# Layer-norm statistics taken one stage earlier, and the identity loaded there

## The chip, the core and the metric

The kernel runs on one core of a Trainium2 chip, as one program that carries a two-layer decoder from end to end. Its engines are TensorE (PE; its weight loads are PEld), VectorE (DVE), ScalarE (ACT), GpSimd (POOL) and SyncE (SP), which issues most transfers. The metric is the device time of the whole program in microseconds.

## The reference, cut to what matters

The activations are x, 8 x 256 tokens of 512 channels in float32. Six residual sublayers follow one another, each on a layer norm of x. The last two are the channel attention (the cross attention of the second layer, over channels, with the context as keys and values) and a mixture of 16 experts with two per token and one shared expert.

```
x = x + _L1_xattn_ref(_layernorm(x, axis=-1), ctx_2048, ctx_2048)
x = x + _L1_ffn_ref(_layernorm(x, axis=-1), L1_ffn_gate_w, ...)

def _layernorm(x, axis=-1, eps=1e-05):
    m = jnp.mean(x, axis=axis, keepdims=True)
    v = jnp.var(x, axis=axis, keepdims=True)
    return (x - m) / jnp.sqrt(v + eps)
```

The mean and the variance in the last line's layer norm are those of the sum that the line before it leaves behind, token by token.

## The kernel before, in words

The tokens lie in 16 tiles of 128 tokens (partitions) by 512 channels. Stages follow one another: a gated recurrence, a cross attention, the first mixture ("moe0", 8 experts), a self attention, the channel attention and the second mixture ("moe1", 16 experts). Both mixtures are one function, `moe`; a few `if`s tell them apart. Each stage is one block of five instruction streams, one per engine, each in the order in which the code is written; semaphores alone tie them together. All engines meet at a barrier between stages. The tile x of the last two stages, the sums of the residual path, stays in SBUF from one to the next.

`channel_attend` goes over 8 blocks of 256 tokens, two tiles each. A step of VectorE (L1709 on) takes the four row maxima of the next block's scores (L1692), normalizes the block after that (L1679 to L1686: bn_stats, bn_aggr, a wait for the deviation that GpSimd computes at L1731 and L1733, the normalization), scales the values (L1705), and adds the finished output to x (L1716). TensorE does the scores of the next block (L1644) and the output of this one (L1655). SP loads x, the context and its transpose, two blocks ahead.

`moe` begins with the layer norm and the router. Its 16 tiles are taken in four lots of four. For a lot, VectorE takes statistics (`statistics`, L2204 and L2207), GpSimd makes the deviation out of them (L2368, L2370), VectorE normalizes into one of two buffers (`normalize`, L2216), TensorE transposes (L1996), ScalarE copies the transpose out of PSUM (L2125) and issues a store of the normalized rows to DRAM (L2130), out of which the experts gather their tokens later. The buffers are used in turn, so that lots 2 and 3 wait for the stores of lots 0 and 1:

```
def normalize(i):
    s = i % 2
    dve.wait_ge(rstd_done, i + 1)
    if i > 1:
        dve.wait_ge(xnT_full, LOT * (i - 1))
        dve.wait_ge(xn_stored[s], 16 * (i // 2))
```

VectorE's order is the statistics of lots 0 and 1, the normalization of lot 0, the statistics of lot 2, the normalization of lot 1, and so on. TensorE puts the scores of a lot against the router (L2007) between the transposes of the next, folds them (L2015), and after the last lot VectorE picks two experts per token, from L2235 on, while TensorE starts on the shared expert (L2038). Then come ranks, tables, gathers, and the expert tiles one by one.

SP issues in a fixed order: in the mixture the identity (L1924), the fold table, the router's weights once VectorE has set their tile to zero, six small tables, and in the second mixture a store of 256 KB and the weights of the shared expert and of experts 0 and 1 (L1903 to L1908). In the first mixture it waits for the stores of the normalized rows before it loads weights. TensorE waits for the first three of these before its first transpose.

Of the kernel before, what the change touches and what calls it, by code (L numbers as in the profile page):

```python
# [1560 lines left out]
def channel_attend(nc, x_in, ctx_in, ctx_t, x):  # L1561
# [6 lines left out]
    with Stage(nc, "cattn") as st:  # L1568
# [12 lines left out]
        rstd = st.sb("rstd", [P, 2, CC])  # L1581
        s_ps = st.ps("s_ps", [P, DC, D])
# [10 lines left out]
        added = st.sem("added")  # L1593
        x_view = x_in.rearrange("(b c p) d -> b p c d", p=P, c=CC)
# [14 lines left out]
        with nc.Block() as block:  # L1609
            @block.sync  # L1610
            def _(sp):
# [17 lines left out]
                for s in range(2):  # L1629
                    load(s, s)  # L1630
                    load_src(s, s)
                lookahead_pairs(sp, B, step, 2)

# [41 lines left out]
            def _(dve):  # L1675
# [32 lines left out]
                def step(n, s):  # L1708
                    if more(n, 1):  # L1709
                        maxima(n + 1, 1 - s)  # L1710
                        if more(n, 2):
                            normalize(n + 2, s)
                        scale_values(n + 1, 1 - s)
                    for t in range(CC):
                        dve.wait_ge(o_full, 2 * CC + CC * n + t + 1)
                        nc.vector.tensor_tensor(x_of(n)[:, t], x_of(n)[:, t], o_ps[:, t], ALU.add).then_inc(added, 1)  # L1716

                dve.sem_inc(added, CC)
# [8 lines left out]
            @block.gpsimd  # L1727
            def _(pool):
                def step(n, s):
                    pool.wait_ge(aggr_done, CC * (n + 1))  # L1730
                    nc.gpsimd.tensor_tensor(var_eps[:], mean_var[:, s, :, 1], eps[:], ALU.add).then_inc(eps_added, 1)  # L1731
                    pool.wait_ge(eps_added, n + 1)
                    nc.gpsimd.tensor_tensor(rstd[:, s], var_eps[:], minus_half[:], ALU.pow).then_inc(rstd_done, 1)  # L1733

                pool.wait_ge(consts, 2)
                lookahead_pairs(pool, B, step, 0)
# [21 lines left out]
def moe(nc, name, order, x, x_here, router_w, bias, w_gate, w_up, w_down, shared, consts, xn_rows, rows, prefetch=None, by_slot=None):  # L1758
# [24 lines left out]
    with Stage(nc, name) as st:  # L1783
# [25 lines left out]
        tri, ones, ident = (st.sb(n, [P, P]) for n in ("tri", "ones", "ident"))  # L1809
# [111 lines left out]
        with nc.Block() as block:  # L1921
            @block.sync
            def _(sp):
                sp.dma_start(ident[:], IDENT).then_inc(router_loaded, 16)  # L1924
# [63 lines left out]
            def _(pe):  # L1988
# [30 lines left out]
                pe.wait_ge(router_loaded, 16 * 3)  # L2019
# [153 lines left out]
            def _(dve):  # L2173
# [14 lines left out]

                nc.vector.memset(minus_half[:], -0.5).then_inc(const_set, 1)
                nc.vector.memset(eps[:], EPS).then_inc(const_set, 1)  # L2190
                nc.vector.memset(rw[:], 0.0).then_inc(rw_zeroed, 1)
                nc.vector.memset(carry[:], 1.0).then_inc(carry_set, 1)
                dve.wait_ge(carry_set, 1)
                nc.vector.memset(carry[:, :, 0], 0.0).then_inc(carry_set, 1)
# [24 lines left out]
                statistics(0)  # L2219
                for i in range(LOTS):  # L2220
                    if i + 1 < LOTS:
                        statistics(i + 1)
                    normalize(i)
# [139 lines left out]
            def _(pool):  # L2363

                pool.wait_ge(const_set, 2)
                for i in range(LOTS):
# [75 lines left out]
def build(nc, a, out):  # L2442
# [13 lines left out]
    def mixture(name, order, x, x_here, bias, shared, rows, prefetch=None, by_slot=None):  # L2456
# [5 lines left out]
            scratch(f"{name}_xn", [N, D]), rows, prefetch, by_slot)  # L2462
# [17 lines left out]
    with Stage(nc, "x5") as st:  # L2480
        x5 = st.sb("x", [P, NT * D])
        channel_attend(nc, x4, a["ctx"], a["ctx_t"], x5)
        mixture("moe1", "g p", x5, None, a["moe1_bias"], tuple(a[f"moe1_{n}"] for n in ("s_gate", "s_up", "s_down")), out)
# [72 lines left out]
```

## Time and profile before

| | |
|---|---|
| median of 3 runs | 2004.28 us (2003.43 to 2004.74) |
| the profiled execution | 2004.9 us, span 2003.1 us |
| busy: PE, DVE, ACT, POOL | 88%, 49%, 32%, 23% of the span |
| mean granted TensorE clock | 0.937 of full speed |
| channel attention | about 1349 to 1470 us of the span |
| second mixture up to its routing | about 1471 to 1506 us |
| its shared expert and tables, then its expert tiles | 1507 to 1642, then to the end |

The busy shares are means over stages with different limits; what holds a stage back is read from that stage's rows. The time of the profiled execution is 1.8 us more than its span, the time around the first and the last instruction.

### The profile page before, as it was taken

What the parts mean: (1) busy time and instruction counts of PE and PEld (TensorE: products, weight loads), DVE (VectorE), ACT (ScalarE), POOL (GpSimd) and SP (SyncE); (2) the same over time, 40 slices, a digit from 0 to 9 for tenths busy, and PEclk for the clock granted to TensorE, in tenths of its full rate; (3) what the DMA queues carried; (4) which work ended last, traced back from release to release, by engine and by line L of the source; (5) the groups of instructions that cost most, each with busy time, mean ns of one, the idle gap of its engine ahead of it and who ended that gap; (6) DMA issues with size and microseconds to landing.
All of it is one profiled execution on the core that took longest, in us unless ns stands there. A gap on an engine that the chain in (4) does not pass through costs nothing. (4 is left out here: it accounts for less than half of the span.)

```text
span 2003.1 us, 38234 instructions
## 1 busy us (share of the span) xinstructions
PE 1766.4 (88%) x13196; PEld 1097.2 (55%) x13196; DVE 978.2 (49%) x1885; ACT 649.6 (32%) x1181; POOL 457.0 (23%) x566
## 2 busy tenths in 40 slices
PE   5994858999999935799979999978979999999987
PEld 4882431222222224688857767743444458888876
DVE  5567978888888553122235555526654211111111
ACT  3561432777777822222211111102221012222211
POOL 1001224244443513310022221100011112333342
PEclk9996985999999966899989999989989999999999
DMA  3014898488888347843121111004251036485652
GB/s 129 15 38 152 287 290 157 91 134 131 131 132 145 49 121 251 265 152 110 42 64 43 47 47 32 27 26 149 94 187 60 21 109 196 105 238 150 156 131 37
DMA packets 141281, 237.39 MB, mean 119 GB/s; under 512 B 24640, under 2 KB 70648, under 8 KB 140464
## 3 DMA queue, kind: packets, MB, share of 16 engines
q1 hardware_dynamic: 102720, 167.38, 32.5%
q0 software_dynamic: 18784, 43.40, 9.5%
q10 hardware_dynamic: 19696, 25.60, 3.6%
q8 instruction: 41, 0.67, 0.1%
q14 instruction: 40, 0.33, 0.1%
HBM read 166.04 MB, written 69.63 MB: 118 GB/s over the span
## 5 line engine op out<-in xcount | busy, mean ns | idle before, releaser
L2088 PEld LDWEIGHTS moe_gu_ps<-moe_xsT,moe_wgu 128*128 128x128 f32 (+1 forms) x3104 | 360.6, 188 | 44.5 <-issue 43.3
L2088 PE MATMUL moe_gu_ps<-moe_xsT,moe_wgu 128*128 128x128 f32 (+1 forms) x3104 | 363.5, 277 | 4.7 <-issue 4.0
L1070 DVE TENSOR_REDUCE xatt_neg_max<-xatt_s_ps 128x1 f32<-128x512 f32 x512 | 318.6, 684 | 50.6 <-PE xatt_s_ps L996 50.3
L1146 ACT ACTIVATE xatt_probs<-xatt_s_ps 128x1024 f32<-128x1024 f32 x256 | 251.1, 1020 | 94.0 <-PE xatt_s_ps L1013 93.8
L2096 PE MATMUL moe_y_ps<-moe_wd,moe_act_t 128*128 128x512 f32 (+1 forms) x388 | 183.3, 604 | 16.6 <-DVE moe_act_t L2336 16.6
L2336 DVE TENSOR_TENSOR moe_act_t<-moe_gate,moe_gu_ps 128x128 f32<-128x128 f32 (+1 forms) x194 | 55.4, 287 | 278.6 <-ACT moe_gate L2163 278.6
L2163 ACT ACTIVATE moe_gate<-moe_gu_ps 128x128 f32<-128x128 f32 (+1 forms) x194 | 53.7, 277 | 402.2 <-PE moe_gu_ps L2088 402.2
L2387 POOL DMA_INDIRECT moe_ring<-moe_xn,moe_slot_token x92 | 88.8, 965 | 193.1 <-ACT moe_xs L2152 65.4
L996 PE MATMUL xatt_s_ps<-xatt_k,xatt_q 102*128 102x512 bf16 x320 | 110.4, 386 | 1.5 <-DVE xatt_neg_max L1070 0.5
L2096 PEld LDWEIGHTS moe_y_ps<-moe_wd,moe_act_t 128*128 128x128 f32 (+1 forms) x388 | 68.9, 194 | 74.8 <-issue 39.7
L996 PE MATMUL xatt_s_ps<-stacks_k,stacks_q 102*128 102x512 bf16 x192 | 76.3, 440 | 26.9 <-DMA xatt_ident<-in_ident 24.6
L1013 PE MATMUL xatt_s_ps<-xatt_q,xatt_k 105*128 105x512 bf16 x320 | 94.6, 379 | 0.8 <-ACT xatt_probs L1146 0.2
L2400 POOL DMA_INDIRECT out<-moe_y,moe_slot_row x32 | 50.8, 1587 | 176.3 <-DVE moe_y L2344 99.4
L2344 DVE TENSOR_SCALAR moe_y<-moe_y_ps,moe_slot_weight 128x512 f32 x40 | 30.0, 751 | 119.0 <-PE moe_y_ps L2096 101.3
L2038 PE MATMUL moe_gu_ps<-moe_ring,moe_wgu 128*128 128x512 f32 (+1 forms) x192 | 85.7, 606 | 1.2 <-ACTq L2137 1.2
L1005 PE MATMUL xatt_out_ps<-xatt_probs,xatt_v 128*32 128x512 f32 x640 | 85.2, 604 | 0.7 <-ACT xatt_probs L1146 0.7
L996 PEld LDWEIGHTS xatt_s_ps<-xatt_k,xatt_q 102*128 102x128 bf16 x320 | 25.0, 97 | 98.2 <-DVE xatt_neg_max L1070 64.7
L1389 PE MATMUL sattn_q_ps<-attn_wd,sattn_ctxT 128*128 128x512 f32 x128 | 62.3, 632 | 7.9 <-ACT sattn_ctxT L1421 7.9
L1644 PE MATMUL cattn_s_ps<-cattn_xn,cattn_src 128*128 128x512 f32 x128 | 58.2, 610 | 12.4 <-DMA cattn_src<-in_ctx 12.4
L996 PEld LDWEIGHTS xatt_s_ps<-stacks_k,stacks_q 102*128 102x128 bf16 x192 | 15.9, 99 | 92.8 <-DVE xatt_neg_max L1070 50.5
L2342 DVE COPY moe_y<-moe_y_ps 128x512 f32 x37 | 25.6, 692 | 80.7 <-PE moe_y_ps L2096 65.4
L1340 PE MATMUL sattn_q_ps<-sattn_xT,attn_wq 128*128 128x128 f32 x512 | 63.1, 283 | 0.9 <-ACT sattn_xT L1412 0.9
(270 smaller groups left out, 2637.6 us busy)
## 6 DMA issues: line engine op xcount, KB each, us to landing
moe_wd<-in_moe_w_down SPq DMA_DIRECT2D x24, 512.0 KB, 7.2
moe_wgu<-in_moe_w_gate SPq DMA_DIRECT2D x16, 704.0 KB, 4.6
moe_wgu<-in_moe_w_up SPq DMA_DIRECT2D x16, 704.0 KB, 6.2
y_rows<-moe_y SPq DMA_DIRECT2D x37, 256.0 KB, 2.1
v_aug<-xproj_v_out SPq DMA_DIRECT2D x8, 1024.0 KB
moe_xn<-moe_ring ACTq DMA_DIRECT2D x8, 1024.0 KB
k_parts<-xproj_part ACTq DMA_DIRECT2D x16, 384.0 KB, 6.5
q_parts<-xproj_part ACTq DMA_DIRECT2D x16, 384.0 KB, 3.8
```

The costliest lines, as they stand in the source:

```text
L996: nc.tensor.matmul(s1_ps[:, s1_bank(g, job)], q[slot][0:MAX_ROW, h, t * P:(t + 1) * P], k[slot][0:MAX_ROW, h, :], start=True, stop=True).t ...
L1005: mm = nc.tensor.matmul(out_ps[at, :], v[slot][:, t, at], probs[:, 2 * (t % 2) + h // 2, h % 2], start=(t == 0), stop=(t == S_TILES - 1), ...
L1013: mm = nc.tensor.matmul(s2_ps[:, pair, r], k[slot][0:DEPTH, h, t * P:(t + 1) * P], q[slot][:, h, :], start=True, stop=True)
L1070: nc.vector.tensor_reduce(neg_max[g % 2][:, j:j + 1], s1_ps[:, bank], AX.X, ALU.max, negate=True).then_inc(max_done, 1)
L1146: nc.scalar.activation(probs[:, u % 4], s2_ps[:, u % 2], ACT.Exp).then_inc(exp_done, 1)
L1340: mm = nc.tensor.matmul(out[:, m * P:(m + 1) * P], w[:, c, m * P:(m + 1) * P], xT[s][:, c], start=(c == 0), stop=(c == DC - 1))
L1389: mm = nc.tensor.matmul(d_ps[:], ctxT[:, c], wd[:, c], start=(c == 0), stop=(c == DC - 1))
L1644: mm = nc.tensor.matmul(s_ps[:, e], src[s][:, c, e * P:(e + 1) * P], xn[s][:, c], start=(c == 0), stop=(c == CC - 1))
L2038: mm = nc.tensor.matmul(gu_ps[0:size, 2 * (m % 2) + g], sgu[:, g, c, at:at + size], xT[:, c, b * BLK:(b + 1) * BLK], start=(c == 0), stop= ...
L2088: mm = nc.tensor.matmul(gu_ps[0:size, m, g * P:(g + 1) * P], wgu[s][:, g, c, at:at + size], xsT[:, c], start=(c == 0), stop=(c == DC - 1))
L2096: mm = nc.tensor.matmul(y_ps[:, 0], act_t[0:size, m], wd[s][0:size, m], start=(m == 0), stop=(m == FT - 1))
L2387: pool.indirect_dma_start(ring[:, at:at + D], None, xn_rows[:, :], bass.IndirectOffsetOnAxis(ap=slot_token[:, n:n + 1], axis=0)).then_inc( ...
```

## The change

Every block of the channel attention but the last gets bn_stats and bn_aggr of its sums, right behind the additions, and GpSimd makes mean and deviation of them and puts them into two tiles that outlive the stage (class `Norms`, with the identity as a third). The identity is loaded at the stage's start, behind the first loads. The second mixture normalizes 14 of its 16 tiles with these numbers and takes statistics of the last two tiles alone, behind the first lot; the memsets of `carry` move behind them, and that of `rw` to the front. TensorE waits for fold table and router's weights only ahead of the first scores.

```
+                def sum_statistics(n, s):
+
+                    dve.wait_ge(added, CC * (n + 2))
+                    dve.wait_ge(sum_aggr_done, CC * (n + 1))
+                    dve.wait_ge(sum_rstd_done, n + 1)
+                    dve.sem_inc(sum_seen, 1)
+                    for t in range(CC):
+                        nc.vector.bn_stats(sum_stats[:, t], x_of(n)[:, t]).then_inc(sum_stats_done, 1)
+                    dve.wait_ge(sum_stats_done, CC * (n + 1))
+                    dve.sem_inc(sum_seen, 1)
+                    for t in range(CC):
+                        nc.vector.bn_aggr(sum_mean_var[:, s, t], sum_stats[:, t]).then_inc(sum_aggr_done, 1)
...
+                def sum_deviation(n, s):
+                    pool.wait_ge(sum_aggr_done, CC * (n + 2))
+                    nc.gpsimd.tensor_tensor(sum_var[:, s], sum_mean_var[:, s, :, 1], eps[:], ALU.add).then_inc(sum_var_done, 1)
+                    nc.gpsimd.tensor_copy(norms.mean[:, bass.ds(n * CC, CC)], sum_mean_var[:, s, :, 0]).then_inc(sum_var_done, 1)
+                    pool.wait_ge(sum_var_done, 2 * (n + 1))
+                    nc.gpsimd.tensor_tensor(norms.rstd[:, bass.ds(n * CC, CC)], sum_var[:, s], minus_half[:],
+                                            ALU.pow).then_inc(sum_rstd_done, 1)
...
-                sp.dma_start(ident[:], IDENT).then_inc(router_loaded, 16)
+                if norms is None:
+                    sp.dma_start(ident[:], IDENT).then_inc(router_loaded, 16)
...
+                            if norms is not None and i == 1:
+                                pe.wait_ge(router_loaded, 16 * 2)
                             scores(i - 1)
...
+                def normalize_known(i):
+                    s = i % 2
+                    if i > 1:
+                        dve.wait_ge(xnT_full, LOT * (i - 1))
+                        dve.wait_ge(xn_stored[s], 16 * (i // 2))
+                    for j in range(LOT):
+                        n = LOT * i + j
+                        if n == Norms.KNOWN:
+                            dve.wait_ge(rstd_done, 1)
+                        mean = norms.mean[:, n:n + 1] if n < Norms.KNOWN else mean_var[:, 0, n - Norms.KNOWN, 0:1]
+                        nc.vector.tensor_scalar(xn[s][:, j], x_tiles[:, n], mean, norms.rstd[:, n:n + 1], ALU.subtract, ALU.mult).then_inc(xn_done, 1)
...
+                    for i in range(LOTS):
+                        normalize_known(i)
+                        if i == 0:
+                            statistics_left()
+                            set_carry()
```

`sum_rstd_done` starts at 2, so the wait of step n asks for GpSimd's work on block n - 2. GpSimd does `sum_deviation(n - 2)` in its step n, behind the deviation of block n.

VectorE's instructions at the end of the channel attention before, from the last maximum (cattn_top) on; x_x is the tile of sums, cattn_o_ps the output of a block:

```order
L1692 TENSOR_REDUCE cattn_top<-cattn_s_ps 128x1
L1694 TENSOR_SCALAR cattn_shift<-cattn_top 128x1
L1700 RECIPROCAL cattn_inv<-cattn_total 128x4
L1705 TENSOR_TENSOR cattn_scaled<-cattn_srcT,cattn_inv 128x1024
L1716 TENSOR_TENSOR x_x<-x_x,cattn_o_ps 128x512 x4
L1609 UNCONDITIONAL_BRANCH
L2172 UNCONDITIONAL_BRANCH
```

And now:

```order
L1714 TENSOR_REDUCE cattn_top<-cattn_s_ps 128x1
L1716 TENSOR_SCALAR cattn_shift<-cattn_top 128x1
L1722 RECIPROCAL cattn_inv<-cattn_total 128x4
L1727 TENSOR_TENSOR cattn_scaled<-cattn_srcT,cattn_inv 128x1024
L1738 TENSOR_TENSOR x_x<-x_x,cattn_o_ps 128x512 x2
L1749 BN_STATS cattn_sum_stats<-x_x 128x6 x2
L1753 BN_AGGR cattn_sum_mean_var<-cattn_sum_stats 128x2 x2
L1738 TENSOR_TENSOR x_x<-x_x,cattn_o_ps 128x512 x2
L1628 UNCONDITIONAL_BRANCH
L2229 UNCONDITIONAL_BRANCH
```

The four additions have come apart into two pairs, one per block, and the statistics of block 6 stand between them; those of block 7 are not taken.

VectorE's instructions at the start of the second mixture before; moe_ring holds the normalized lots, moe_carry belongs to the later ranks:

```order
L2189 MEMSET moe_minus_half 128x4
L2190 MEMSET moe_eps 128x4
L2191 MEMSET moe_rw 128x128
L2192 MEMSET moe_carry 128x256
L2194 MEMSET moe_carry 128x16
L2204 BN_STATS moe_stats<-x_x 128x6 x4
L2207 BN_AGGR moe_mean_var<-moe_stats 128x2 x4
L2204 BN_STATS moe_stats<-x_x 128x6 x4
L2207 BN_AGGR moe_mean_var<-moe_stats 128x2 x4
L2216 TENSOR_SCALAR moe_ring<-x_x,moe_mean_var,moe_rstd 128x512 x4
L2204 BN_STATS moe_stats<-x_x 128x6 x4
L2207 BN_AGGR moe_mean_var<-moe_stats 128x2 x4
```

And now, where x_mean and x_rstd are the two tiles of `Norms`:

```order
L2251 MEMSET moe_rw 128x128
L2252 MEMSET moe_minus_half 128x4
L2253 MEMSET moe_eps 128x4
L2288 TENSOR_SCALAR moe_ring<-x_x,x_mean,x_rstd 128x512 x4
L2292 BN_STATS moe_stats<-x_x 128x6 x2
L2295 BN_AGGR moe_mean_var<-moe_stats 128x2 x2
L2247 MEMSET moe_carry 128x256
L2249 MEMSET moe_carry 128x16
L2288 TENSOR_SCALAR moe_ring<-x_x,x_mean,x_rstd 128x512 x10
L2288 TENSOR_SCALAR moe_ring<-x_x,moe_mean_var,x_rstd 128x512 x2
```

The first normalization stands behind three memsets, and the only statistics left stand behind it; the last ten and two normalizations follow each other with their waits alone between them.

## Rows read from the trace of the kernel before

**Rows 1.** Chain of waits, 1460 to 1512: start us, us, engine, tile and line, count.

```profile
1479.39 11.19 DMA moe_xn<-moe_ring
...
1505.67 0.44 DVE moe_most L2235
...
1506.75 5.64 PE moe_gu_ps L2038 x7
```

**Rows 2.** Busy times by stretch: stretch, length, PE, PEld, DVE, ACT, POOL, PEclk, DMA share, GB/s.

```profile
1507.00:1642.00 135.00, 135.00 (x358) 62.38 (x358) 42.20 (x73) 12.28 (x17) 17.26 (x10) 0.98 0.11 36
```

**Rows 3.** Timeline, 1470 to 1500: start us, us, engine, line, operation, count [idle before <-releaser].

```profile
1471.26 0.06 DVE L2189 MEMSET moe_minus_half<- 128x4 f32 x1 [1.08 <-PEq L53]
...
1471.35 0.17 DVE L2191 MEMSET moe_rw<- 128x128 f32 x1
...
1477.38 0.54 SPq L1908 DMA_DIRECT2D moe_wd<-in_moe_s_down  x1
1477.39 1.89 DVE L2216 TENSOR_SCALAR moe_ring<-x_x,moe_mean_var,moe_rstd 128x512 f32<-128x512 f32 x4
...
1478.05 3.81 PE L1996 MATMUL moe_y_ps<-moe_ident,moe_ring 128*128 128x128 f32 x16 [8.60 <-DVE moe_ring L2216]
...
1481.99 1.89 DVE L2216 TENSOR_SCALAR moe_ring<-x_x,moe_mean_var,moe_rstd 128x512 f32<-128x512 f32 x4
...
1490.70 1.92 DVE L2216 TENSOR_SCALAR moe_ring<-x_x,moe_mean_var,moe_rstd 128x512 f32<-128x512 f32 x4 [4.04 <-DMA moe_xn<-moe_ring]
...
1495.19 1.92 DVE L2216 TENSOR_SCALAR moe_ring<-x_x,moe_mean_var,moe_rstd 128x512 f32<-128x512 f32 x4 [2.57 <-DMA moe_xn<-moe_ring]
```

**Rows 4.** Timeline of the first mixture's start, 725 to 770.

```profile
735.98 0.39 ACTq L2130 DMA_DIRECT2D moe_xn<-moe_ring  x1
...
739.16 1.97 PE L1996 MATMUL moe_y_ps<-moe_ident,moe_ring 128*128 128x128 f32 x8 [0.70 <-DVE moe_ring L2216]
...
743.18 3.87 DVE L2216 TENSOR_SCALAR moe_ring<-attn_x,moe_mean_var,moe_rstd 128x512 f32<-128x512 f32 x8
...
745.97 1.07 PE L1996 MATMUL moe_y_ps<-moe_ident,moe_ring 128*128 128x128 f32 x8
...
759.29 0.29 DVE L2235 TENSOR_REDUCE moe_most<-moe_r_ps 128x16 f32<-128x128 f32 x1 [11.57 <-PE moe_r_ps L2015]
```

**Rows 5.** Busy times by stretch, stores of both mixtures and the shared expert's start.

```profile
736.00:738.00 2.00, 2.00 (x10) 1.57 (x9) 2.00 (x4) 1.33 (x3) 0.00 (x0) 0.50 0.52 206
738.00:740.00 2.00, 1.30 (x7) 0.90 (x6) 1.97 (x9) 0.84 (x2) 1.18 (x2) 0.50 0.85 318
1484.00:1486.00 2.00, 2.00 (x11) 0.33 (x9) 2.00 (x4) 0.91 (x2) 0.00 (x0) 0.50 1.05 401
1510.00:1512.00 2.00, 2.00 (x4) 0.86 (x3) 1.83 (x6) 0.00 (x0) 0.00 (x0) 0.60 0.00 0
```

**Rows 6.** Timeline of VectorE in the channel attention, two stretches.

```profile
1395.67 0.69 DVE L1692 TENSOR_REDUCE cattn_top<-cattn_s_ps 128x1 f32<-128x512 f32 x1 [0.92 <-PE cattn_s_ps L1644]
...
1397.39 0.69 DVE L1692 TENSOR_REDUCE cattn_top<-cattn_s_ps 128x1 f32<-128x512 f32 x1 [0.84 <-PE cattn_s_ps L1644]
...
1401.80 1.29 DVE L1679 BATCH_NORM_STATS2 cattn_stats<-x_x 128x6 f32 x2
1403.24 0.25 DVE L1683 BATCH_NORM_AGGREGATE cattn_mean_var<-cattn_stats 128x2 f32<-128x6 f32 x2 [0.16 <-DVE cattn_stats L1679]
...
1466.06 0.69 DVE L1716 TENSOR_TENSOR x_x<-x_x,cattn_o_ps 128x512 f32<-128x512 f32 x1 [2.75 <-PE cattn_o_ps L1655]
1469.49 0.69 DVE L1716 TENSOR_TENSOR x_x<-x_x,cattn_o_ps 128x512 f32<-128x512 f32 x1 [2.75 <-PE cattn_o_ps L1655]
```

**Rows 7.** Timeline of GpSimd in one block of the channel attention.

```profile
1389.70 0.19 POOL L1731 TENSOR_TENSOR cattn_var_eps<-cattn_mean_var,cattn_eps 128x2 f32<-128x2 f32 x1 [12.65 <-DVE cattn_mean_var L1683]
1389.97 0.70 POOL L1733 TENSOR_TENSOR cattn_rstd<-cattn_var_eps,cattn_minus_half 128x2 f32<-128x2 f32 x1
```

**Rows 8.** DMA issues, 1470 to 1506: tile, count, KB each, us from issue to landing.

```profile
moe_wd<-in_moe_s_down SPq DMA_DIRECT2D x1, 192.0 KB, 11.3
```

More of the change, by code:

```diff
@@ L1755, in chunked, with moe @@
     return [(at, min(P, f - at)) for at in range(0, f, P)]
-def moe(nc, name, order, x, x_here, router_w, bias, w_gate, w_up, w_down, shared, consts, xn_rows, rows, prefetch=None, by_slot=None):
+def moe(nc, name, order, x, x_here, router_w, bias, w_gate, w_up, w_down, shared, consts, xn_rows, rows, prefetch=None, by_slot=None,
+        norms=None):
     E, _, F = w_gate.shape
@@ L1808, in moe @@
         slot_weight = st.sb("slot_weight", [P, A])
-        tri, ones, ident = (st.sb(n, [P, P]) for n in ("tri", "ones", "ident"))
+        tri, ones = (st.sb(n, [P, P]) for n in ("tri", "ones"))
+        ident = norms.ident if norms is not None else st.sb("ident", [P, P])
         rev = st.sb("rev", [P, E])
@@ L2365, in _ @@
                 pool.wait_ge(const_set, 2)
-                for i in range(LOTS):
+                if norms is not None:
+                    left = NT - Norms.KNOWN
+                    pool.wait_ge(aggr_done, left)
+                    nc.gpsimd.tensor_tensor(var_eps[:, 0, 0:left], mean_var[:, 0, 0:left, 1], eps[:, 0:left],
+                                            ALU.add).then_inc(eps_added, 1)
+                    pool.wait_ge(eps_added, 1)
+                    nc.gpsimd.tensor_tensor(norms.rstd[:, Norms.KNOWN:NT], var_eps[:, 0, 0:left], minus_half[:, 0:left],
+                                            ALU.pow).then_inc(rstd_done, 1)
+                for i in range(LOTS) if norms is None else ():
                     pool.wait_ge(aggr_done, LOT * (i + 1))
@@ L2454, in build, with mixture @@
     inverses = scratch("inverses", [B + 2, GROUP, GROUPS * D])
-    def mixture(name, order, x, x_here, bias, shared, rows, prefetch=None, by_slot=None):
+    def mixture(name, order, x, x_here, bias, shared, rows, prefetch=None, by_slot=None, norms=None):
         w = [a[f"{name}_{n}"] for n in ("w_gate", "w_up", "w_down")]
@@ L2461, in mixture @@
              a["ids"], a["pad_ids"]),
-            scratch(f"{name}_xn", [N, D]), rows, prefetch, by_slot)
+            scratch(f"{name}_xn", [N, D]), rows, prefetch, by_slot, norms)
     with Stage(nc, "attn") as st:
@@ L2481, in build @@
         x5 = st.sb("x", [P, NT * D])
-        channel_attend(nc, x4, a["ctx"], a["ctx_t"], x5)
-        mixture("moe1", "g p", x5, None, a["moe1_bias"], tuple(a[f"moe1_{n}"] for n in ("s_gate", "s_up", "s_down")), out)
+        norms = Norms(st, a["ident"])
+        channel_attend(nc, x4, a["ctx"], a["ctx_t"], x5, norms)
+        mixture("moe1", "g p", x5, None, a["moe1_bias"], tuple(a[f"moe1_{n}"] for n in ("s_gate", "s_up", "s_down")), out,
+                norms=norms)
 def layouts(i):
```

59 lines of the change are left out of this document (47 added, 12 removed).

## The prediction

> **What bounds the kernel now.** I read the chain of waits first, cut to the stretch where the channel attention hands over to the second mixture. Its longest piece is no computation: from 1479.39 the chain runs for 11.19 us on the store of the normalized rows. It goes on to the first routing step (L2235, 1505.67) and the start of the shared expert (1506.75) [rows 1]. From there the busy times by stretch show TensorE without a gap, 135.00 of 135 us [rows 2], and what follows, the expert tiles, is released by TensorE's results and by tiles done. So what brings 1506.75 forward brings the end forward by as much.
>
> Then the timeline ahead of 1505.67 [rows 3]. VectorE is at memsets and two lots of statistics from 1471.26 on; only at 1477.39 does it normalize lot 0, and TensorE, idle for 8.60 us, gets its first tile at 1478.05. Lot 1 follows at 1481.99, behind a third lot of statistics. Lots 2 and 3 reuse the two buffers and wait for the stores of lots 0 and 1: 4.04 us until 1490.70 and 2.57 us until 1495.19. Two things hold the logits back, then: a late first lot, and stores that take 11.2 us.
>
> The first mixture runs the same code without weight loads beside the stores, since there SP waits for the stores first. Its store 0 is issued at 735.98, and at 743.18 VectorE normalizes lots 2 and 3 in one go, without a wait [rows 4]. The busy times by stretch show why: 206 and 318 GB/s in two stretches of 2 us are 0.41 and 0.64 MB, the 1.05 MB of a store, all moved 4.0 us after its issue [rows 5]. There TensorE and ScalarE set the pace: 20.13 us from lot 1's first transpose (739.16) to L2235 (759.29).
>
> Last, the channel attention itself: within a block VectorE waits for TensorE ahead of each maximum, 0.92 us ahead of the first and 0.84 ahead of each of the next three [rows 6].
>
> **The change, part by part.**
>
> *Statistics in the channel attention.* Seven blocks get two bn_stats and two bn_aggr behind their additions: 1.29 + 0.16 + 0.25 us, and a wait of VectorE for its own additions, which I put at the 0.16 that stands between stats and aggregation: 1.86 us [rows 6]. Queued behind them is the next block's first maximum, which has 0.92 us to spare. It starts some 0.95 late and the next one's 0.84 of idle time takes up nearly all of that; the third's takes the last 0.1, well ahead of the normalization that TensorE's next block needs. The last block with statistics has its cover in the 2.75 us that VectorE idles ahead of the addition at 1466.06. Price: 0. Without that cover it would be 7 x 1.86 = 13.0 us.
>
> *The three GpSimd operations per block* (the power took 0.70 us [rows 7]; with an addition and a copy that I put at 0.2 to 0.3 each, 1.3 in all) run while GpSimd waits 12.65 us for its next block. VectorE's new wait for them asks for those of two blocks earlier. Price: 0; the other bound is a rival below.
>
> *The identity* is one more 64 KB load behind the first loads of the channel attention, and nothing waits for it before the end of that stage. It leaves the head of SP's queue in the mixture, so that what follows there (tables, a store of 256 KB, the weights) is issued one issue earlier, about 0.4 us. TensorE no longer waits for SP ahead of its first transpose, only for the fold table and the router's weights ahead of the first scores, 2 us after lot 1 begins. Price: 0. The first mixture only has its memsets in another order, ahead of a wait for data: 0.
>
> *The mixture's start.* Ahead of the first normalization three memsets now stand; two memsets, 8 bn_stats and 8 bn_aggr go. The first memset was at 1471.26; with the router's 0.17 and two short ones the normalization starts at about 1471.5 instead of 1477.39, 5.9 us earlier, and ends at 1473.4. The two tiles left (1.29 + 0.16 + 0.25) and the moved memsets (0.4) end at 1475.5, and lot 1 starts there instead of at 1481.99: 6.5 earlier. TensorE has its first tile of it 0.6 later, at 1476.05.
>
> *The store waits.* Store 0 was issued 2.0 us behind its normalization's start, which now makes 1473.6. At the first mixture's pace lot 2 is transposed 6.8 us behind lot 1 (745.97 against 739.16), here at 1482.9, so its normalization must start by 1482.3, which leaves store 0 8.7 us. Lower bound 4.0 us [rows 5], upper 11.2 as now [rows 1]. The weights that it shares the engines with now are issued about 2 us behind it or later (the shared expert's last piece at 1477.38), so most of it moves before them: I take 6.5 us, nearer to the first mixture's row, done at 1480.1. Store 1, issued about 1477.6, was done 4.5 us behind store 0 (1495.19 against 1490.70): 1484.6, where lot 3 needs it at 1487.0. Both waits are then off the path, and the pace of TensorE and ScalarE is late next.
>
> *The shared expert's weights.* Beside the weight loads the store took 11.2 us, without them 4.0 [rows 1, 5]. The Trainium skill (DMA: Bandwidth & Descriptors, section "Issuing engines are not separate DMA queues") says that DMAs from all issuing engines run on the same 16 engines and interleave; by that rule a store moved forward takes its time from the loads behind it, and if that reached TensorE the third rival's time would come out in place of the sum. The two rows agree with the rule.
>
> How late the weights can be follows from rows: their last piece was issued at 1477.38 and landed 11.3 us later, at 1488.7 [rows 3, 8]. Two stores of 1.05 MB put ahead of it at 401 GB/s [rows 5] add 5.2 us: 1493.9 at the latest, and TensorE wants it at 1497.3.
>
> *The sum.* L2235 comes at 1476.05 + 20.13 = 1496.2 instead of 1505.67: -9.5 us, and the shared expert starts at 1497.3. Bounds: with stores as slow as now, store 0 is done at 1484.8 and the 15.0 us from 1490.70 to 1505.67 follow, 1499.8: -5.9. On the other side stands TensorE's clock. Eight transposes took 1.97 us at 1.2 GHz in the first mixture and 1.07 once it had risen to 2.4 [rows 4]; if lot 1 ran at the higher level, three such pieces (two pairs of tiles, one set of scores) would save 2.7: -12.2. And the shared expert's first 7 matmuls took 5.64 us at the lower level, which ended at about 1511.6 (a mean of 0.60 from 1510 to 1512) [rows 1, 5]; without it they take half, with twice of it as much more, 2.8 us either way. TensorE rests 2.6 us now (last matmul ahead of the addition at 1469.49, first transpose at 1472.1) where it rested 8.6, but what follows is sparser than matmuls back to back: I leave the clock as it was.
>
> The profiled execution took 2004.9 us (span 2003.1). 2004.9 - 9.5 = 1995.4; it lies 0.6 above the median of the runs shown, 2004.28, so the forecast is 1994.8.
>
> **The rivals.**
>
> *The stores still decide* (22 in 100). They go on taking 11 us because the many queued pieces of the weights get in ahead. For it: only 2 us lie between the store's issue and the weights'. Against: the first mixture moved a whole store in 4. Lot 2 starts at 1484.8; the gain is 5.9 by the 15.0 us above, 7.0 by the first mixture's 13.9: about 1997.9.
>
> *The clock stays high through lot 1* (7 in 100), since TensorE starts 6 us sooner after its last dense work: 12.2 us, 1992.1.
>
> *The weights become the bound* (3 in 100): the shared expert waits for them until about 1506, and the gain is gone: 2004. Against it are the 3.4 us between 1493.9 and 1497.3.
>
> *Slower: a ring of VectorE and GpSimd* (5 in 100). Its place is VectorE's wait for GpSimd ahead of the new statistics. If that stood for the block's own GpSimd work, each of seven blocks would cost 1.86 + 1.3 us less the 0.92 to spare, 2.2, in all 15.7; less 9.5 that is +6.2: 2010.5. It decides from 1.4 us per block on. Against it: the code asks for two blocks earlier, and the four idle waits of a block add up to 0.92 + 3 x 0.84 = 3.4 us.
>
> **How the numbers follow.** The forecast has 63 in 100, with 1992 to 1997.5 as its own range (the shared expert's clock either way). The slow stores carry the range to 1999.0, half of the high clock to 1991.8; what is left out is the tail of each and the two last rivals. A measurement here tells no change from one of about 0.2%, 4 us. Faster by more: the forecast, the high clock and most of the slow stores, 0.89. Within: the weights and the rest of the slow stores, 0.06. Slower: 0.05.
>
> **What would show it.** In the changed kernel's timeline the first normalization stands 0.3 us behind the first memset, and TensorE's first transpose within 3 us of its last matmul in the channel attention. Lot 2's normalization starts without a wait for the store, or a short one; one of more than 2 us speaks for the slow stores. From lot 1's first transpose to L2235 it is 20 us. The channel attention's span stays the same to 0.5 us; an idle TensorE there, or late third and fourth maxima, would prove the cover wrong. A gap of TensorE just ahead of the shared expert that a weight load ends is the third rival. And if the stretch from the shared expert's start to the end changes by more than 3 us, the sum has missed a part of the kernel.

## The result, and the profile after

The changed kernel takes 1992.24 us in the median of 6 runs (1989.50 to 1998.37); the kernel before, run beside it, 2004.51 (2003.43 to 2011.14, 6 runs). The ratio is 0.9943, with a 95% interval of 0.9928 to 0.9958. That is 12.3 us less in this comparison; the forecast was 9.5 less and a time of 1994.8. Two repetitions give 0.9953 (0.9937 to 0.9969) and 0.9943 (0.9930 to 0.9955); all 18 runs of the changed kernel have a median of 1993.4 us, all 80 of the kernel before that stand beside the experiments one of 2004.7: 11.3 us less. The profiled execution took 1992.06 us with a span of 1990.3.

The timeline of the second mixture's start in the changed kernel, the answer to [rows 3] (start us, us, engine, line, operation, count, idle time before and its releaser):

```profile
1468.34 0.17 DVE L2251 MEMSET moe_rw<- 128x128 f32 x1 [1.16 <-PEq L53]
1468.44 0.54 DVE L2288 TENSOR_SCALAR moe_ring<-x_x,x_mean,x_rstd 128x512 f32<-128x512 f32 x1
...
1469.04 1.11 PE L2050 MATMUL moe_y_ps<-x_ident,moe_ring 128*128 128x128 f32 x8 [2.58 <-DVE moe_ring L2288]
...
1470.46 0.45 ACTq L2187 DMA_DIRECT2D moe_xn<-moe_ring  x1
...
1474.16 0.39 ACTq L2187 DMA_DIRECT2D moe_xn<-moe_ring  x1
...
1475.36 1.92 DVE L2288 TENSOR_SCALAR moe_ring<-x_x,x_mean,x_rstd 128x512 f32<-128x512 f32 x4 [1.30 <-DMA moe_xn<-moe_ring]
...
1483.87 1.01 DVE L2288 TENSOR_SCALAR moe_ring<-x_x,x_mean,x_rstd 128x512 f32<-128x512 f32 x2 [6.59 <-DMA moe_xn<-moe_ring]
...
1492.94 0.42 DVE L2321 TENSOR_REDUCE moe_most<-moe_r_ps 128x16 f32<-128x256 f32 x1 [6.96 <-PE moe_r_ps L2069]
...
1494.03 16.02 PE L2095 MATMUL moe_gu_ps<-moe_ring,moe_wgu 128*128 128x512 f32 x32 [1.19 <-ACTq L2194]
```

The first normalization now stands right behind the first memset, and TensorE rests 2.58 us there instead of 8.60. From the first memset to the routing step (L2235 before, L2321 now) it is 24.60 us; before it was 1505.67 - 1471.26 = 34.41: 9.8 less. The store waits are still there, 1.30 and 6.59 us long, but the chain of waits no longer goes through them. The chain's pieces around lot 3 (start us, us, what), where before an 11.19 us store stood [rows 1]:

```profile
1483.54 1.06 PE moe_r_ps L2069 x8
1484.60 0.99 PE moe_y_ps L2050 x8
1485.59 0.99 PE moe_gu_ps L2061 x8
...
1491.12 1.73 PE moe_r_ps L2069 x8
```

The folding of lot 1 (the first row; the scores against the router are put together there) ends where lot 3's first transposes begin: TensorE was busy until the tile was there. What follows is as long as before. From 1494 on TensorE is as dense as in [rows 2] (stretch, length, PE, PEld, DVE, ACT, POOL, granted clock, DMA share, GB/s), and from the shared expert's start to the end of the span it is 496.27 us against 496.35:

```profile
1494.00:1630.00 136.00, 135.31 (x358) 62.52 (x358) 43.03 (x75) 12.55 (x17) 17.25 (x10) 0.98 0.17 57
```

**Where the rest of the time went.** One profile of each kernel can't split 12 us to the last 2, so three profiles of each are set beside each other by stage (the columns are named by the experiments below; each number is the distance between two rows of a timeline, such as the first memset of a stage and its routing step):

| us | before | again | memset_order | mean | after | again | third | mean | change |
|---|---|---|---|---|---|---|---|---|---|
| span's start to the first mixture's memset | 722.96 | 724.93 | 724.07 | 723.99 | 722.01 | 724.06 | 725.87 | 723.98 | 0.0 |
| to its routing step | 36.33 | 35.80 | 36.30 | 36.14 | 34.24 | 33.70 | 33.03 | 33.66 | -2.5 |
| to the channel attention's memset | 590.34 | 588.23 | 587.35 | 588.64 | 590.75 | 588.83 | 587.64 | 589.07 | +0.4 |
| to the second mixture's memset | 121.63 | 120.90 | 121.44 | 121.32 | 121.34 | 122.57 | 121.39 | 121.77 | +0.4 |
| to its routing step | 34.41 | 34.76 | 34.54 | 34.57 | 24.60 | 23.49 | 24.55 | 24.21 | -10.4 |
| shared expert to the end | 496.35 | 497.70 | 498.31 | 497.45 | 496.27 | 497.97 | 498.04 | 497.43 | 0.0 |

The change's own place gives 10.4 us. Another 2.5 come out of the first mixture, whose code is the same but for the order of three memsets.

### The profile page after: what moved, and what is told of

It reads as the page before. It is cut to its first block and busy times, and to the rows that moved or that the text cites. A ratio compares the mean times of both kernels' runs of the same rounds, so it can differ in the third digit from the quotient of the medians.

```text
span 1990.3 us, 38288 instructions
## 1 busy us (share of the span) xinstructions
PE 1759.9 (88%) x13196; PEld 1093.0 (55%) x13196; DVE 978.6 (49%) x1885; ACT 648.9 (33%) x1181; POOL 459.3 (23%) x581
```

## The experiments

**The changed kernel again, twice.** No edit.

> The changed kernel once more, as the control of what follows. Open is where some 3 of the 12.3 us come from that lie ahead of the second mixture: the profiled run began its first mixture 0.9 us sooner, and TensorE's clock rose there at 736.5 instead of 743.3, which made that mixture's routing 2 us shorter. If the change brings that about (its memsets stand in another order there), the new profile shows the early rise again, and the time is 1992.2 to within 1. If it is chance, the new profile may show 1.97 us for the eight transposes at 738 as before, and the time lies 2 us higher, near 1994.5.

> The changed kernel a third time, as the control beside the two others. Twelve runs so far have a median of 1993.05 us and a span of 1989.5 to 1998.4; the mixture's start took 24.60 and 23.49 us, and 26.39 in the kernel with tripled statistics. Expected: a median between 1992 and 1996.5 and a start between 23.4 and 26.5.

Measured: medians of 1996.16 and 1993.41 us, mixture starts of 23.49 and 24.55 us, first mixtures of 33.70 and 33.03. The third set lies where it was expected. The second doesn't: its first mixture was short again, for which a time of 1992.2 to within 1 was expected, and the median came 4 us higher. The median of a single set of six moves by that much here. In the first of these two profiles TensorE's clock is back at its higher level in lot 1. The rows of its timeline show what that does (as above):

```profile
1473.62 1.18 PE L2050 MATMUL moe_y_ps<-x_ident,moe_ring 128*128 128x128 f32 x8 [0.23 <-DVE moe_ring L2288]
...
1484.23 1.00 DVE L2288 TENSOR_SCALAR moe_ring<-x_x,x_mean,x_rstd 128x512 f32<-128x512 f32 x2 [6.14 <-DMA moe_xn<-moe_ring]
...
1484.83 1.11 PE L2050 MATMUL moe_y_ps<-x_ident,moe_ring 128*128 128x128 f32 x8 [1.47 <-DVE moe_ring L2288]
```

TensorE is done with lots 1 and 2 sooner and now waits 1.47 us for lot 3, which waited for store 1; the chain of waits of this profile goes through that store for 9.14 us from 1474.99 on. So the 6.59 us wait of the first profile was hidden by a hair, and where TensorE's clock rises earlier it is on the path.

**Statistics without use.** The second mixture takes its own, as before.

```
-        mixture("moe1", "g p", x5, None, a["moe1_bias"], tuple(a[f"moe1_{n}"] for n in ("s_gate", "s_up", "s_down")), out,
-                norms=norms)
+        mixture("moe1", "g p", x5, None, a["moe1_bias"], tuple(a[f"moe1_{n}"] for n in ("s_gate", "s_up", "s_down")), out)
```

> Statistics, deviations and the early load of the identity stay in the channel attention, but the second mixture uses none of them and runs as before: the cost of the added work by itself. My theory (idle time of VectorE covers it): the stretch of the channel attention from its first memset to the mixture's is the 121.6 us of before to within 0.5, and the time is 2004.5, or up to 3 less if the part ahead of the second mixture came with the change. Rival 1 (nothing covers it): 7 x 1.86 = 13 us more, 2017. Rival 2 (ring of VectorE and GpSimd): 2.2 us a block, 15.7 us more.

Measured: 2004.42 us, ratio 0.9995 (0.9983 to 1.0007); channel attention 122.36 us, mixture's start 34.15. Both rivals (13 and 15.7 us) are out. The channel attention is 0.7 us longer than before, which is more than the 0.5 expected, but the difference lies ahead of the added work. The first addition to x comes 30.66 us behind the stage's first memset, where it came at 29.28 to 30.00 in the three profiles without statistics. From there to the last addition it is 1468.91 - 1379.06 = 89.85 us, and 1469.49 - 1379.63 = 89.86 in the kernel before: the added work is free, as the cover theory said.

What moves the stage's start is TensorE's clock. The 32 score matmuls there took 15.81 us in the changed kernel's first profile and 17.08 in the second; from 1358 to 1360 the granted clock was 0.95 in the first and still 0.50 in the second, whose channel attention is 1.2 us longer. Whether the identity's load has a part in that is not shown: with it the first addition came at 29.62 to 31.18 us in ten profiles, without it at 29.28 to 30.00 in four. How the cover works is seen in the timeline of VectorE in one block of the changed kernel, the answer to [rows 6]:

```profile
1378.66 1.29 DVE L1749 BATCH_NORM_STATS2 cattn_sum_stats<-x_x 128x6 f32 x2 [0.26 <-DVE x_x L1738]
1380.10 0.25 DVE L1753 BATCH_NORM_AGGREGATE cattn_sum_mean_var<-cattn_sum_stats 128x2 f32<-128x6 f32 x2 [0.15 <-DVE cattn_sum_stats L1749]
1380.27 0.66 DVE L1714 TENSOR_REDUCE cattn_top<-cattn_s_ps 128x1 f32<-128x512 f32 x1
...
1382.37 0.69 DVE L1714 TENSOR_REDUCE cattn_top<-cattn_s_ps 128x1 f32<-128x512 f32 x1 [0.43 <-PE cattn_s_ps L1666]
...
1384.09 0.69 DVE L1714 TENSOR_REDUCE cattn_top<-cattn_s_ps 128x1 f32<-128x512 f32 x1 [0.84 <-PE cattn_s_ps L1666]
```

The first maximum follows the statistics without a pause, the third waits 0.43 us and the fourth the 0.84 of before: two of the four pauses have been used up.

**Statistics three times.**

```
+        REPEAT = 3
...
+                    for r in range(REPEAT - 1):
+                        for t in range(CC):
+                            nc.vector.bn_stats(idle_stats[:, r, t], x_of(n)[:, t])
```

> The changed kernel with its two bn_stats done three times in every block with statistics; the further results are not read by anything. It adds 2 x 1.29 = 2.6 us of VectorE to each of seven blocks, 18 in all. In the changed kernel VectorE still waits for TensorE some 1.4 us a block ahead of the maxima and 1.1 ahead of the additions. Cover theory: the two idle times take up most of it, 0 to 1.2 us a block are late, 0 to 8 us in all, and the waits of the maxima for TensorE are gone. If there were no cover: +18 us. If the cover were much wider than I read it: 0.

Measured: 1996.16 us, ratio 0.9958 (0.9942 to 0.9974), within the changed kernel's own runs; channel attention 122.56 us, where the changed kernel's profiles have 121.34 to 122.57. That much comes and goes with the clock at the stage's start. From the first addition to the last it is 1464.21 - 1373.12 = 91.09 us, 1.2 more than the 89.85 of the changed kernel. So of 18 us more of VectorE 1.2 show; the cover is wider than I read it from the maxima. The waits of VectorE in the channel attention show it (what waited, for what: us in total, times, longest), first of the changed kernel:

```profile
DVE cattn_top L1714 <- PE cattn_s_ps L1666: 11.4, 16, 0.8
...
DVE x_x L1738 <- PE cattn_o_ps L1677: 7.6, 7, 2.7
```

then with the statistics three times:

```profile
DVE cattn_top L1716 <- PE cattn_s_ps L1668: 2.9, 4, 0.8
DVE x_x L1740 <- PE cattn_o_ps L1679: 2.5, 2, 1.4
```

The pauses ahead of the additions are used up along with those ahead of the maxima. With 5.4 us of the 19.0 left, the cover no longer hides all of the added work.

**The identity late.**

```
-                sp.dma_start(norms.ident[:], norms.ident_dram).then_inc(ident_loaded, 16)
...
-                if norms is None:
-                    sp.dma_start(ident[:], IDENT).then_inc(router_loaded, 16)
+                sp.dma_start(ident[:], IDENT).then_inc(router_loaded, 16)
...
-                if norms is None:
-                    pe.wait_ge(router_loaded, 16 * 3)
+                pe.wait_ge(router_loaded, 16 * 3)
...
-                            if norms is not None and i == 1:
-                                pe.wait_ge(router_loaded, 16 * 2)
```

> The changed kernel, but the identity is loaded at the head of SP's queue in the second mixture again and TensorE waits for it, the fold table and the router's weights ahead of its first transpose. Theory A (loads count): the three issues take 0.4 us each behind the stage's start and the last lands 1.9 us later, at about 1471.2, so TensorE starts lot 0 2.1 us later than the 1469.04 of the changed kernel, and lot 1 some 1.5 us later behind it: routing step, and time, 1.0 to 2.1 us later. Theory B (the lots' normalizations alone set the pace, as the sum took it): lot 1's normalization stays at 1472.2 and lot 0 is caught up by then, 0 to 0.4 us.

Measured: 1998.76 us, ratio 0.9969 (0.9957 to 0.9982); the mixture's start takes 1494.98 - 1466.38 = 28.60 us, 4.4 more than the mean of the changed kernel's. Theory B is out, and theory A was too small by half. The timeline:

```profile
1466.38 0.17 DVE L2244 MEMSET moe_rw<- 128x128 f32 x1 [1.16 <-PEq L53]
...
1469.00 5.09 PE L2046 MATMUL moe_y_ps<-moe_ident,moe_ring 128*128 128x128 f32 x24 [4.50 <-DMA moe_rw<-in_moe_router]
...
1470.24 0.43 ACTq L2180 DMA_DIRECT2D moe_xn<-moe_ring  x1
...
1476.46 1.92 DVE L2281 TENSOR_SCALAR moe_ring<-x_x,x_mean,x_rstd 128x512 f32<-128x512 f32 x4 [4.36 <-DMA moe_xn<-moe_ring]
...
1485.01 1.00 DVE L2281 TENSOR_SCALAR moe_ring<-x_x,x_mean,x_rstd 128x512 f32<-128x512 f32 x2 [6.64 <-DMA moe_xn<-moe_ring]
...
1485.61 1.61 PE L2046 MATMUL moe_y_ps<-moe_ident,moe_ring 128*128 128x128 f32 x8 [2.96 <-DVE moe_ring L2281]
```

TensorE starts 2.62 us behind the memset instead of 0.70, as theory A said, since the router's weights have to land. Theory A ended there, but the 1.9 us go on into the stores. ScalarE issues store 0 behind its copy of lot 0's first tile, 3.86 us behind the memset instead of 2.12. That is 0.6 us ahead of the first weight load instead of 3.1, and the store takes 6.2 us instead of 4.9. Store 1 is done 18.6 us behind the memset instead of 15.5, and TensorE waits 2.96 us for lot 3. Against the mean of the three profiles of the changed kernel store 1 is done 3.3 us later, which is that much of the 4.4. The other 1.1 come behind lot 3's normalization, where TensorE's granted clock was down to 0.50 from 1487 to 1489. The edit brings back two things, the late load and TensorE's wait for all three loads ahead of its first transpose; how much belongs to either is not shown, and the load that ended the wait was the router's, not the identity.

**The identity alone.** Statistics and identity as in the changed kernel, but the second mixture uses only the identity.

```
-                norms=norms)
+                early=norms.ident)
```

> Statistics and identity are taken in the channel attention as in the changed kernel, and the second mixture uses the early identity alone: TensorE waits for no load ahead of its first transpose, but statistics and normalizations of all lots are done there as before. With late normalizations nothing waited for the identity (lot 0's first tile came 6.5 us behind the stage's first memset, the router's weights 2.4), so theory A: the mixture's start takes 34.2 to 34.8 us as before, and the time stays 2003 to 2005; the early identity is worth something only together with the early normalization. Theory B (the earlier issue of the stores and weights behind it counts by itself): 1 to 3 us less.

Measured: 2004.31 us, ratio 0.9996 (0.9985 to 1.0007), mixture's start 33.71 us. That start is 0.5 below what theory A gave and 0.9 below the mean of before, a little less than the 1 us that theory B asked for; the time doesn't move, as theory A said. As long as the first normalization comes at 6 us, nothing waits for the identity. The 4 us or so of the run above exist only together with the early normalization.

**Four buffers**, so that no normalization waits for a store. The two more are tiles (`values`) that are used only later.

```
+        if norms is not None:
+            xn += [v[:].rearrange("p t c a -> p (t c a)")[:, 0:LOT * D].rearrange("p (j d) -> p j d", j=LOT) for v in values]
...
-                    s = i % 2
-                    if i > 1:
-                        dve.wait_ge(xnT_full, LOT * (i - 1))
-                        dve.wait_ge(xn_stored[s], 16 * (i // 2))
+                    s = i % len(xn)
```

> The changed kernel, but lots 2 and 3 are normalized into two further buffers, so that no normalization waits for a store. In the changed kernel store 1 was done 8.5 us behind store 0, and lot 3's normalization waited 6.59 us for it. Theory A (TensorE and ScalarE set the pace; the wait is hidden, by a hair): the 6.6 us wait goes, the stretch from the mixture's first memset to its routing step stays 24.6 us to 0.4, the time 1992.2 to within 1. Theory B (lot 3 still decides): the stretch shortens by 1 to 2.5 us and so does the time, 1990 to 1991. Against both: stores 2 and 3, issued sooner, could push the shared expert's weights back past 1494, which would show as a gap of TensorE ahead of the shared expert.

Measured: 1993.50 us beside 1996.16 for the changed kernel run together with it, ratio 0.9943 (0.9928 to 0.9958), which overlaps with its 0.9937 to 0.9969. The mixture's start: 1490.88 - 1469.17 = 21.71 us, 1.8 to 2.9 less than in the changed kernel's profiles, so theory B by the trace; the time lies above the 1990 to 1991 that it gave. No gap stands ahead of the shared expert. The timeline where lots 2 and 3 are normalized:

```profile
1474.80 2.82 DVE L2287 TENSOR_SCALAR moe_values<-x_x,x_mean,x_rstd 128x512 f32<-128x512 f32 x6
...
1477.53 1.00 DVE L2287 TENSOR_SCALAR moe_values<-x_x,moe_mean_var,x_rstd 128x512 f32<-128x512 f32 x2
...
1483.10 1.07 PE L2052 MATMUL moe_y_ps<-x_ident,moe_values 128*128 128x128 f32 x8
```

Lot 3 is ready at 1478.5, and TensorE takes it at 1483.10 without idle time. Beside the second profile of the changed kernel, in which the clock was at the higher level from lot 1 on as it is here, the start is 1.8 us shorter, about the 1.47 us that TensorE waited there.

**Four buffers, and the last statistics behind lot 1**, run twice.

```
-                        if i == 0:
+                        if i == 1:
                             statistics_left()
```

> Four buffers as before, and the statistics of the two tiles left, with the carry's memsets, stand behind lot 1's normalization instead of ahead of it. Lot 1's tiles come some 1.9 us sooner, and TensorE's waits within and behind lot 0 (0.33 + 0.59 + 0.42 us with four buffers) shrink to ScalarE's pace: the stretch from first memset to routing step 21.0 to 21.7 us at a high clock instead of 21.7. Time 1993 to within 1.5. If the pace of TensorE and ScalarE sets lot 0 as well, nothing changes.

> Four buffers and the late statistics once more, beside the changed kernel. If the store wait of lot 3 costs what the profiles say (starts of 21.7 and 22.3 us against 23.5 to 26.4), it is 1.2 to 4 us faster than the changed kernel of this call, and the start takes 21.5 to 22.5 us; if the wait is hidden, the two are within 1 us.

Measured: 1991.78 and 1991.01 us, ratios 0.9939 (0.9925 to 0.9953) and 0.9923 (0.9910 to 0.9936); starts of 22.31 and 21.58 us. The changed kernel run together with the second had a median of 1993.41, 2.4 us more, within the 1.2 to 4 expected; all six runs with four buffers (1988.72 to 1992.54) lie below all six of it (1993.20 to 1995.77), though the two intervals overlap a little (0.9930 to 0.9955 for the changed kernel). The later statistics by themselves show no gain: starts of 22.31 and 21.58 us stand against 21.71 without them, and 21.0 to 21.7 were expected. This is the fastest version found, by about 2 us.

**The weights held back.**

```
                 if shared is not None:
+                    for s in range(2):
+                        sp.wait_ge(xn_stored[s], 16)
+                    sp.sem_inc(seen_sp, 1)
                     load_weights(sp, sgu, sd, shared, s_loaded, s_loaded)
```

> The changed kernel, but SP issues the shared expert's weights only when the stores of lots 0 and 1 are done. Theory A (the weights in the queues make store 1 slow): store 1 takes 4 to 5 us instead of 9.7, lot 3 is normalized within 1.5 us of lot 2's end, and the stretch from first memset to routing step is 21.7 (what it takes with four buffers and a high clock) to 24.2 us instead of 23.5 to 24.6. The weights, issued from about 1479 on, would land by 1489 and are wanted at 1492 to 1494: no gap of TensorE. Time 1990 to 1993.5. Theory B (two stores one behind the other are slow by themselves): store 1 still takes 9 us, time as the changed kernel's.

Measured: 1993.02 us, ratio 0.9943 (0.9925 to 0.9960); start 22.51 us. Two rows of the timeline and one of the DMA issues (tile, count, KB each, us from issue to landing):

```profile
1478.65 0.37 ACTq L2190 DMA_DIRECT2D moe_xn<-moe_ring  x1
...
1484.42 1.00 DVE L2291 TENSOR_SCALAR moe_ring<-x_x,x_mean,x_rstd 128x512 f32<-128x512 f32 x2 [2.65 <-DMA moe_xn<-moe_ring]
```

```profile
moe_wd<-in_moe_s_down SPq DMA_DIRECT2D x1, 192.0 KB, 9.1
```

Store 1 takes 5.8 us (1478.65 to 1484.42) instead of the 9.2 to 9.7 of the changed kernel's profiles, and TensorE has no wait for lot 3. Theory A holds: the weights in the queues make store 1 slow. It is a bit over the 4 to 5 I gave; store 2 was issued at 1482.77, in its last 1.7 us, which may be why. The weights come later than expected, since SP waits for store 1 until 1484.40, and still in time: the last piece, issued at 1486.52, landed at about 1495.6, and TensorE starts the shared expert at 1496.42 with no longer pause than before. The start is 1.7 us shorter than the mean of the changed kernel's; the time, 1993.02 against 1993.4 for all runs of the changed kernel, doesn't show it, and medians of six move by more than that. The profiled execution took 1995.80 us, with a first mixture of 36.05.

**The kernel before again, and its memsets in the changed order.**

```
+                nc.vector.memset(rw[:], 0.0).then_inc(rw_zeroed, 1)
                 nc.vector.memset(minus_half[:], -0.5).then_inc(const_set, 1)
                 nc.vector.memset(eps[:], EPS).then_inc(const_set, 1)
-                nc.vector.memset(rw[:], 0.0).then_inc(rw_zeroed, 1)
```

> The kernel before once more, for a second profile of it. The first mixture's start (first memset to routing step) took 36.3 us in the first profile of before and 34.2, 33.7, 35.9, 34.8 and 33.8 in five kernels in which it has the same instructions, by when TensorE's clock rose. If that is chance, a second profile of before may show any value between 33.7 and 36.3; if the changed kernel's order of memsets brought the early rise, 36 again. The second mixture's start (34.41 us) moves by up to 2 us with the clock too: 32 to 35.

> The kernel before with one edit: both mixtures set the router's tile to zero ahead of the two constants, as the changed kernel does. The first mixture's start took 35.8 to 36.3 us in the four profiles whose second mixture normalizes late, and 33.0 to 36.1 in the nine in which it normalizes early, though its instructions are the same in all but the first two. If the moment of the clock's rise is chance, any value between 33 and 36.3 may come; if something in the program as a whole ties the low values to the changed second mixture, 35.8 to 36.3 again. The order of the memsets itself: 0.

Measured: 2002.96 us, ratio 0.9991 (0.9980 to 1.0002), and 2005.06, ratio 0.9995 (0.9981 to 1.0008); the first mixture's start took 35.80 and 36.30 us. The order of the memsets isn't it. But chance doesn't look good either: all five profiles in which the second mixture normalizes late have 35.8 to 36.3 us there, seven of the nine in which it normalizes early 33.0 to 34.8, and the other two 35.95 and 36.05. What differs is the clock. The first mixture's lot 1 in the repetition of before, then in the changed kernel (timelines):

```profile
740.56 1.97 PE L1996 MATMUL moe_y_ps<-moe_ident,moe_ring 128*128 128x128 f32 x8 [0.69 <-DVE moe_ring L2216]
742.46 1.94 PE L2007 MATMUL moe_gu_ps<-moe_ring,moe_rw 128*32 128x512 f32 x8
```

```profile
738.13 1.11 PE L2050 MATMUL moe_y_ps<-moe_ident,moe_ring 128*128 128x128 f32 x8 [0.85 <-DVE moe_ring L2275]
739.17 1.07 PE L2061 MATMUL moe_gu_ps<-moe_ring,moe_rw 128*32 128x512 f32 x8
```

The same instructions take about half the time where the clock has risen already: it was granted at 0.50 from 740 to 744 in the first, and at 1.00 from 738 to 740 in the second. Why it rises earlier in most profiles of the new programs, two stages ahead of the changed code, stays open.

## Why the prediction was right, and where it was not

*Statistics, GpSimd's operations: price 0.* Held: 2004.42 us with all of them and no use, and 89.85 us from the first addition to the last against 89.86. The wait for VectorE's own additions was 0.26 us in the block shown, put at 0.16. The reading of the cover was too narrow, as it counted the pauses ahead of the maxima alone; tripled statistics cost 1.2 us of 18. The sign that the prediction named, a channel attention the same to 0.5 us, came in the first profile (121.34 against 121.63) and not in the second (122.57), by the clock at the stage's start. The ring of VectorE and GpSimd did not come about.

*The identity: price 0.* True of the load, and the sum counted on it being there. But the prediction listed it among edits that change nothing, and that is wrong: with the late load and its wait back, 4.4 us of the gain at the mixture's start are lost by the profiles, 2.6 by the medians of the two kernels run together. The early load was shown to be worth nothing alone and, with the wait that it takes away, much together with the early normalization.

*The mixture's start.* Forecast: first normalization 5.9 us sooner, lot 1 at 4.2 us behind the first memset (1475.5 - 1471.26). Measured: lot 1 at 1472.16, 3.8 us behind it. The rest of TensorE was 2.58 us, forecast 2.6.

*The stores.* This is the step that was mis-sized. Store 0 took 4.9 us (1470.46 to 1475.36), forecast 6.5, which is better. Store 1 was forecast 4.5 us behind store 0; it was done 8.5 behind it (1483.87 - 1475.36) and took 9.7 from its issue. The 4.5 came from two stores of before that both ran in the middle of the weight loads [rows 3]; now store 0 runs ahead of the weights and store 1 among them, so the distance between them grows. With the weights held back it took 5.8. The forecast of the pace survived since the slack that the sum gave lot 3, 2.4 us (needed at 1487.0, done at 1484.6), was about as big as the error: store 1 was done 15.5 us behind the first memset, forecast 13.3 (1484.6 - 1471.26), so 2.2 late. In the first profile lot 3's tiles came just in time, in the second 1.47 us late. The wait that the prediction called off the path is at the edge of it, and its list of signs named only lot 2's wait, which was short, 1.30 us. That the time came out with this term wrong is luck: against the 4.0 us too little between the stores stood a store 0 that was done 1.8 us sooner than forecast, and a slack that held the rest.

*The shared expert's weights.* At the latest 1493.9 by the forecast, 22.6 us behind the first memset; the last piece was issued at 1475.40 and landed 12.3 us later, 1487.7, 19.4 behind it, on this row of the DMA issues of the changed kernel, where it was 11.3 before [rows 8]:

```profile
moe_wd<-in_moe_s_down SPq DMA_DIRECT2D x1, 192.0 KB, 12.3
```

TensorE started the shared expert at 1494.03: the third rival is out. In the second and third profile of the changed kernel the same piece took 14.3 and 12.7 us; in the five profiles in which no store of normalized rows was issued ahead of it, it took 9.1 to 11.5. So stores and loads take from each other here in both directions: store 1 took 9.7 us among the loads and 5.8 with the loads held back, and the load 12.3 to 14.3 behind two stores. The Trainium skill (DMA: Bandwidth & Descriptors, section "Issuing engines are not separate DMA queues") says that DMAs of all issuing engines share the same 16 engines and interleave; the traces agree with it.

*The sum.* Forecast: 9.5 us from the mixture's start. Measured: 9.8 in the profile, 10.4 in the mean of three against three. From lot 1's first transpose to the routing step it took about 20.2 us (lot 1's first tile stands within the row 1471.70 3.01 of TensorE, at about 1472.7), forecast 20.13. The clock was left as it was by the forecast. In the first and third profile that is so; in the second it stood at the higher level from lot 1 on, which is the second rival, and what it could have given was partly eaten by store 1. Busy times of the changed kernel's first profile and of the second at the same place (columns as above; the clock is the third number from the end):

```profile
1474.00:1476.00 2.00, 2.00 (x12) 0.51 (x10) 0.70 (x3) 1.09 (x2) 0.00 (x0) 0.50 0.81 258
```

```profile
1474.00:1476.00 2.00, 2.00 (x18) 0.87 (x16) 0.88 (x2) 1.20 (x3) 0.64 (x2) 1.00 1.07 383
```

*The first mixture: price 0.* Missed by 2.5 us in the profiles (36.14 to 33.66). Not the memsets' order, and not explained. It is most of the distance between the forecast's 9.5 and the 12.0 by which the mean span of the three profiles fell. The medians gave 12.3, 8.6 and 11.4 us in the three comparisons, 11.3 over all runs.

*The rivals.* "The stores still decide" had the mechanism half right: store 1 did go on taking near 10 us among the weights. But store 0 did not, and so lot 2 came in time; at 1997.9 it gave too small a gain.

## What to carry to other kernels

When statistics or constants are taken a stage ahead, look for every other thing that the first instruction of the later stage waits for: here an early normalization and an early 64 KB load, which lets TensorE start without waiting for loads, are worth about 10 us together, the normalization 6 without the load, and the load alone nothing. A distance between two transfers holds only as long as both run in the same company; once one of them moves out of a crowd of weight loads, size each from a row with the company it will have. And where a forecast lies within 2 us, one profile of each kernel is not enough: three of each showed how much belongs to the place that was changed, and left the cause of the other 2.5 us open.

## What the runs showed of the hardware

The moment at which TensorE's granted clock rises in sparse stretches differs from execution to execution of the same kernel: lot 1's 8 transposes of the second mixture ran at the higher level in one profile of the changed kernel and at the lower in two. The start of the second mixture took 24.60, 23.49 and 24.55 us in these three, and 26.39 with the statistics three times, where the clock fell to the lower level for lot 3. There TensorE had rested 1.50 us ahead of lot 3 and was granted 0.50 from 1482 to 1486; in the second profile of the changed kernel it had rested 1.47 us at the same place and was granted 1.00 from 1485 to 1489. In the first mixture, whose start took 33.0 to 36.3 us, the rise came earlier in most profiles of the programs whose second mixture is changed, with no cause found.
